# A run of 24 matmuls on constants ahead of each group's turn on TensorE, in layers 1 to 4 of a sparse graph network

**Trace summary.** How to read it: one execution, slowest core, us unless ns; L and a number is a source line. 1 busy time by engine, 2 the same in 40 slices (tenths; PEclk the granted TensorE clock), 3 DMA queues, 4 the chain that set the end, 5 groups by cost and what they waited for, 6 DMA issues and landing times.

```text
span 2359.6 us, 40505 instructions
## 1 busy us (share of the span) xinstructions
PE 1690.9 (72%) x12263; PEld 1410.6 (60%) x12326; DVE 1667.4 (71%) x7071; ACT 959.1 (41%) x1277; POOL 1376.4 (58%) x1420
## 2 busy tenths in 40 slices
PE   4657677776776558888895866765888885776665
PEld 3324454454454558777784856654777775776665
DVE  2568888888888655878875554444777776687776
ACT  4567777777774013333331211111333231333232
POOL 3023443433533666777746777777577775677773
PEclk9778887888787555656655555555555555555555
DMA  9999999999995121222212222222122222122211
GB/s 328 310 381 413 401 398 409 408 395 405 405 405 195 26 33 23 36 33 33 32 24 32 36 36 35 33 35 33 28 34 36 36 33 32 26 35 35 34 31 22
DMA packets 133819, 337.22 MB, mean 143 GB/s; under 512 B 76749, under 2 KB 78797, under 8 KB 100782
## 3 DMA queue, kind: packets, MB, share of 16 engines
q1 hardware_dynamic: 89774, 286.41, 32.2%
q0 software_dynamic: 43840, 48.49, 13.2%
HBM read 321.38 MB, written 13.40 MB: 142 GB/s over the span
## 4 chain that ended last, share of the span: by engine, by line
DMA 27%; PE 26%; issue 16%; DVE 14%; POOL 8%; ACT 6%; DVEq 1%; SPq 1%; ACTq 0%; POOLq 0%
DMA adjq<-adj 23%; PE ps L801 15%; POOL arena L574 8%; PE ps L646 5%; DMA arena<-table,arena 3%; ACT arena L1021 2%; PE ps L864 2%; PE ps L783 2%; PE ps L661 2%; ACT arena L1032 2%; DVE arena L1548 1%; ACT arena L1009 1%; DVE arena L1601 1%; SPq L477 1%; DVE arena L1515 1%
## 5 line engine op out<-in xcount | busy, mean ns | idle before, releaser
L574 POOL DMA_INDIRECT arena<-table,arena x1226 | 1216.8, 993 | 849.8 <-issue 412.5
L801 PE MATMUL ps<-arena 128*128 128x66 f32 x3680 | 736.9, 396 | 165.1 <-DVE arena L1601 86.4
L801 PEld LDWEIGHTS ps<-arena 128*128 128x128 f32 x3680 | 725.7, 308 | 176.3 <-issue 140.5
L1009 ACT ACTIVATE arena<-adjq 128x2048 bf16<-128x2048 int32 x256 | 489.0, 1910 | 209.3 <-DMA adjq<-adj 207.4
L1032 ACT ACTIVATE arena<-arena 128x1408 f32<-128x1408 bf16 (+3 forms) x128 | 189.2, 1479 | 586.1 <-DVE arena L1515 331.0
L1515 DVE TENSOR_SCALAR arena<-arena 128x128 bf16<-128x128 bf16 x1536 | 372.6, 275 | 3.1 <-issue 3.1
L744 PE MATMUL ps<-arena 128*128 128x74 bf16 (+2 forms) x1729 | 303.9, 346 | 15.0 <-issue 14.7
L744 PEld LDWEIGHTS ps<-arena 128*128 128x128 bf16 x1792 | 146.0, 117 | 179.8 <-issue 125.2
L1021 ACT ACTIVATE arena<-ps 128x512 bf16<-128x512 f32 (+1 forms) x300 | 157.6, 577 | 170.9 <-PE ps L864 170.8
L574 POOL DMA_INDIRECT adjq<-table,arena x144 | 141.8, 985 | 98.9 <-DMA table<-tab 56.9
L783 PE MATMUL ps<-arena 128*128 128x48 bf16 x1518 | 70.8, 213 | 167.1 <-DVE arena L1548 166.6
(11 more groups left out here) (192 smaller groups left out, 2008.1 us busy)
## 6 DMA issues: line engine op xcount, KB each, us to landing
adjq<-adj SPq DMA_DIRECT2D x256, 1024.0 KB, 8.8
arena<-table,arena POOLq DMA_INDIRECT x1226
table<-tab SPq DMA_DIRECT2D x80, 138.0 KB, 3.4
adjq<-table,arena POOLq DMA_INDIRECT x144
arena<-x_turned SPq DMA_DIRECT2D x1, 2048.0 KB, 15.1
result<-nodes SPq DMA_DIRECT2D x16, 128.0 KB, 2.0
w<-weights SPq DMA_DIRECT2D x1, 346.8 KB
nodes<-x SPq DMA_DIRECT2D x1, 0.2 KB, 22.7
```

Of the source, the lines that this page charges most:

```text
L574: pool.indirect_dma_start(feat_of(l, g, b)[:, e, :], None, rows, bass.IndirectOffsetOnAxis(ap=idx[:, at:at + 1], axis=0)).then_inc(gathere ...
L801: mm = pe.matmul(ps[:, 6, k * TC:(k + 1) * TC], row(j), edges(e), start=first, stop=last)
L1009: act.activation(ab[:, b, r * QC:(r + 1) * QC], adjq[:, r, :], ACT.Copy, accum_out=rs[:, bass.ds(t, 1), r]).then_inc(converted, 1)
```

**Timings so far.**

- time, median of 3: 2359.31 us (2358.07 to 2362.01)
- profiled execution: its time, its span: 2361.21 us, 2359.6 us
- TensorE matmuls busy: 1690.9 us (72%), weight loads 1410.6 us (60%)
- VectorE, ScalarE, GpSimd busy: 1667.4 us (71%), 959.1 us (41%), 1376.4 us (58%)
- granted TensorE clock, 0 to 745 us: 0.82 of full speed
- granted TensorE clock, 800 to 1150 us: 0.58
- granted TensorE clock, from 1150 us in 400 us pieces: 0.53, 0.50, 0.51
- L801 matmuls, from 745 us on: 3210, median 421 ns each, 275 ns the shortest
- 46 sums of L801 in a row at a granted clock of 0.50 (layer 3, at 1684.80 us): 10.05 us
- L783 waited for VectorE L1548, from 745 us on: 126.1 us in 32 waits
- L801 waited in layer 2 (1250 to 1600 us) for the issue of gathers or for their data: 92.4 us in 13 waits
- the chain that ended last, whole span: DMA 27%, TensorE 26%, issue 16%, VectorE 14%, GpSimd 8%, ScalarE 6%

**Task.**

```python
def _gat_layer(h, adj_mask, W_l, lw, lb, a):
    Wh = h @ W_l
    L1, L2 = (lw[:C], lw[C:])
    u = Wh @ L1 @ a
    v = Wh @ L2 @ a
    c = lb @ a
    e = jax.nn.leaky_relu(u + v.T + c, negative_slope=ALPHA)
    scores = jnp.where(adj_mask, e, NEG_INF)
    att = jax.nn.softmax(scores, axis=1)
    return jax.nn.elu(att @ Wh)
...
for i in range(GDEP):
    h = ALPHA * x + (1.0 - ALPHA) * _gat_layer(h, mask, W[i], lin_w[i], lin_b[i], attn[i])
    outs.append(h)
ho = jnp.concatenate(outs, axis=-1)
return ho @ mlp_w + mlp_b
...
x = _layernorm(x + _L0_gnn_ref(x, adj, L0_gnn_W, L0_gnn_lin_w, L0_gnn_lin_b, L0_gnn_attn, L0_gnn_mlp_w, L0_gnn_mlp_b), axis=-1)
x = _layernorm(x + _L1_gnn_ref(x, adj, L1_gnn_weight, L1_gnn_bias), axis=-1)
x = _layernorm(x + _L2_gnn_ref(x, adj, L2_gnn_weight_w, L2_gnn_weight_a, L2_gnn_bias), axis=-1)
x = _layernorm(x + _L3_gnn_ref(x, adj, L3_gnn_W, L3_gnn_a), axis=-1)
```

**Change tried.**

`awake(24)` is put at the head of each turn of `sparse(l)`. It multiplies a constant 128 x 128 identity by 512 columns of the constant `sid` 24 times, all in bf16, into PSUM bank 5, which `own_to_edges` overwrites later in the same turn. Nobody reads what it makes, and nothing is waited for ahead of it but program order. It is left out for group 0 of each layer, so there are 15 runs in each of four layers, 60 runs and 1440 matmuls in all.

```diff
+                def awake(n):
+
+                    for _ in range(n):
+                        pe.matmul(ps[:, OWN_BANK, :], identb, sid[:, 0:4, :].rearrange("p b c -> p (b c)"), start=True, stop=True)
+
                 def turn_of(g, i, b):
+                    if has(g) and not (isinstance(g, int) and g == 0):
+                        awake(24)
                     if gat and has(g):
                         gn = g + (gats_before(l) * NGR + 1)
                         pe.wait_ge(q_ready, gn)
```

**Effect.** Slower: a run takes 5.8% more time than it did.

The changed kernel took 2498.41 us (2497.54 to 2500.38) against 2360.66 us for the one before, timed beside it: a ratio of 1.0585, with a 95% interval of 1.0566 to 1.0603. It is 5.9% slower. The profiled executions have spans of 2498.8 and 2359.6 us, so the traces show 139.2 us of it.

What follows compares the result with a forecast made beforehand. Each layer was taken as bound by TensorE's turn and GpSimd's gathers, nearly equal; 3 to 4 us growth a turn, less spare time, gave 15 x 4.5 = 68 us at most, cut to about 50: 2408 us, range 2330 to 2470 us.

Steps and rivals of the forecast that it cites:

- Two loops of nearly the same length, TensorE's and the gathers': From 745 us on, a layer is set by TensorE's turn (22.3 us layer 1, 20.0 us layer 3) and GpSimd's gathers.
- The 22 us forecast for the gathers of a group: GpSimd's gathers: one in about 1.3 us, so 17 chunks need about 22 us.
- The run takes about 7 us, with 9 slow and 15 fast matmuls: Added matmuls ahead of each turn: 0.43 us each at half clock, 0.21 us at full, clock rising some 4 us in.
- The short work between the run and the sums gains 1.5 to 3 us: TensorE work behind the added matmuls, ahead of the sums: a faster clock should save 1.5 to 3 us a turn.
- The sums gain 0 to 2 us: The 46 sums of a turn: clock expected to fall early in them, so they save only 0 to 2 us.
- the strongest other way: Clock holds through all sums: a turn gains 5 us there, 2.5 us before; about 2325 us; chance of faster 0.26.
- A turn grows by 3 to 4 us net: TensorE's turn: the added matmuls less what the clock gives back lengthen it by 3 to 4 us.
- The spare time takes this down to 2, 1 and 1.5 us in layers 1, 3 and 4: TensorE's 0 to 3 us to spare absorbs part of each turn's growth, leaving about 2, 1 and 1.5 us.
- The same spare in every turn: Layers 1, 3 and 4: one leftover growth per layer counted for all 15 turns, 15 x 4.5 = 68 us at most.
- Layer 2 costs nothing: Layer 2: TensorE waits longer than the added matmuls last, so no growth is left there.
- The last reduction, from 68 to 50 us: Total over the layers: 68 us at most, less what runs in other waits, so about 50 us.

**Why the direction was right and the size was wrong.**

The main cause: the 24 matmuls take 5.8 to 7.3 us at the head of TensorE's turn and give back 1 to 3.5 us of it, because the clock that they raise is down again, or nearly, when the long work of the turn, the sums over the edges, begins. In layer 4 those 46 sums took 10.05 us with and without the change. In layers 1, 3 and 4 a turn of TensorE grew by 4.6 us on average, and only 1.4 us of that went into time in which TensorE had waited for gathered features. Moving the same 24 matmuls to just ahead of the sums shows it: the sums then took 5.25 us, and the kernel 2343.8 us instead of 2498.4 us, 0.7% under the kernel before. That place also lets the run start in a wait (0.9 us in layer 3, 2.9 us in layer 4), so the 155 us between the two places are not the clock's alone.

Point by point:

- **Two loops of nearly the same length, TensorE's and the gathers'.** Right. Before, the chain through layer 4 was 68% gathers, their issue and their landing, and TensorE waited for features in part of the turns. After, TensorE's own sums and the new run are 67% of it, and no turn of layers 1, 3 and 4 waits for features. With the run just ahead of the sums TensorE waited several us a turn for features, and layers 3 and 4 stayed at 323.5 and 326.5 us (326.2 and 323.1 us before). The 22 us forecast for the gathers of a group were right too: 17 of them took 21.8 us in layer 3 while they ran without a break, and 22.0 us on the mean of layer 4.
- **The run takes about 7 us, with 9 slow and 15 fast matmuls.** Right within its error: 5.8 to 7.3 us in these layers. A run of 24 at 2.4 GHz alone would be about 5.2 us, so the shortest had about 3 slow ones (an estimate from 0.22 and 0.43 us a matmul).
- **The short work between the run and the sums gains 1.5 to 3 us.** Right for 2.7 us in layer 1 against its turns at 1.2 GHz and for 1.8 us in layer 3, too high for layer 4, where two of the pieces are missing and it was 1.1 us.
- **The sums gain 0 to 2 us.** Within the range, but at its low end: none in layer 4, 0.5 us over all 15 turns of layer 1, and 1 us a turn on average in layer 3 (most took 8.2 to 8.8 us, some 10.05 us). The outcome that was named as the strongest other way, that the clock holds through the sums, did not come true at this place.
- **A turn grows by 3 to 4 us net.** Right for layer 3 (20.0 to 23.9 us), too low for layer 4 (18.85 to about 23.9 us). Over all turns of layers 1, 3 and 4 the growth was 5.0, 4.0 and 4.8 us: these layers took 143.2 us longer, and 64.1 us of waits for features went away besides.
- **The spare time takes this down to 2, 1 and 1.5 us in layers 1, 3 and 4.** This is the step that failed, and it failed from both sides: the growth was too small, as just said, and the spare time taken off it too large. The forecast left 4.5 us of some 10.5 us, so it took off 6 us in the three layers together, 90 us over 15 turns; the waits that could be taken off were 22.3, 15.8 and 26.0 us, 64.1 us in all. What was left in the last 12 turns of each layer was 3.1, 2.4 and 2.4 us, 95 us over these 36 turns where the forecast had 54.
- **The same spare in every turn.** Also wrong. In the first three turns of a layer the gathers have run ahead and nothing is waited for, so the whole growth counts, and the sums of the first two gained nothing (13.47 us and 10.05 us, as before): 5.4 us a turn, or 48.5 us in three layers, where the forecast had 13.5. 94.7 and 48.5 us, less 2 us in layer 2 and 2 us elsewhere, are the 139.2 us between the traces.
- **Layer 2 costs nothing.** Right: 306.6 us before, 304.6 us after, since most runs stood where 4 to 8.5 us had been spent waiting for gathers.
- **The last reduction, from 68 to 50 us.** It had no row behind it, and went the wrong way.

That the clock's rise is worth something, and that the loss is not a disturbance peculiar to the wide matmuls, was shown with narrow float32 matmuls of the same total length: 2557 us instead of 2498 us. That the run's length is otherwise paid in full was shown with 48 matmuls: 2777 us. With 4 matmuls, a run of 1.5 us, the kernel took 2359.3 us, no more than before.

**What to carry to other kernels.**

Work that only raises the clock is worth what comes directly behind it, so put it right ahead of the longest stretch of matmuls, and best in a wait that is already there; here the same 24 matmuls cost 5.9% at the head of the turn and gained 0.7% ahead of the sums. When two loops are close in length, add up the waits that the trace shows in each layer: that sum (here 22.3, 15.8 and 26.0 us) is all that work added at the head of a turn can hide in. Ask separately about the turns in which nobody waits. Then see how far the other loop lets a gain go: sums that took 5.25 us instead of 10.05 us were worth only 0.7%, since the gathers took as long as before, about 22 us for a group.

**What the runs showed of the hardware.**

- TensorE can be busy without a break and stay at 1.2 GHz. In 21 us of float32 matmuls of 66 columns with a weight load each, with no idle time, the granted clock was 0.50. The Trainium skill, in TensorE: Matmul & The Clock Gate, section "What's actually happening", says "the default state is throttled, and activity releases the throttle"; the trace of this kernel agrees for the wide bf16 matmuls, behind which the clock stood at 1.00 (1738.20 to 1741.00 us), while in those 21 us of narrow float32 ones it was not released.
- The same float32 matmuls ran at 2.4 GHz where they found it: 46 of their records took 5.24 to 5.25 us directly behind the wide run in all full turns of layers 1, 3 and 4, and 10.05 us at 1.2 GHz. With about 8 us of short work with waits in between, the clock fell inside them (8.2 to 8.8 us in most turns of layer 3) or was gone (10.05 us in layer 4).
- Behind four wide matmuls, 1.5 to 1.7 us, the clock was up for the short work in the turns of layer 3 shown (L646 took 1.09 us where it had taken 1.97 us), though the sums behind it ran at 1.2 GHz again. What in the mix of work raises the clock is left open.
- A float32 matmul of the program is two records, so 23 of them are "x46" in the timeline, and a run of 30 showed as 60 records and took 13.01 us.
